# Extra units of a factorization-machine kernel: products from collected columns in SBUF, rows rebuilt for pooling alone

**Profiler page.** How to read it: one execution, slowest core, us unless ns; L and a number is a source line. 1 busy time by engine, 2 the same in 40 slices (tenths; PEclk the granted TensorE clock), 3 DMA queues, 4 the chain that set the end, 5 groups by cost and what they waited for, 6 DMA issues and landing times.

```text
span 199.1 us, 4433 instructions
## 1 busy us (share of the span) xinstructions
PE 166.5 (84%) x1821; PEld 72.6 (36%) x1821; DVE 144.2 (72%) x170; ACT 119.7 (60%) x222; POOL 99.6 (50%) x113
## 2 busy tenths in 40 slices
PE   0441949989989999999999999999999999997800
PEld 0440213224223233434343334434353444796300
DVE  4197056582999939699987999797999969796200
ACT  2001427768687878878877967868767866604400
POOL 2277777777777777777777777776000000000000
PEclk9995588999999999999999999999999999999975
DMA  1041111111111421111511115111012000000000
GB/s 11 7 76 29 29 26 29 28 30 26 26 28 30 63 45 28 29 27 28 80 26 30 26 27 77 31 28 26 8 25 30 0 3 2 3 3 0 0 0 0
DMA packets 17228, 5.09 MB, mean 26 GB/s; under 512 B 15212, under 2 KB 15545, under 8 KB 17209
## 3 DMA queue, kind: packets, MB, share of 16 engines
q0 software_dynamic: 3328, 3.41, 7.5%
q1 hardware_dynamic: 13647, 1.40, 5.5%
q10 hardware_dynamic: 234, 0.01, 0.1%
HBM read 3.77 MB, written 0.00 MB: 19 GB/s over the span
## 4 chain that ended last, share of the span: by engine, by line
PE 56%; POOL 20%; issue 8%; DVE 4%; SPq 2%; DMA 2%; ACT 1%; DVEq 0%
PE z_ps L357 28%; POOL emb L318 20%; PE s_ps L371 15%; PE g_ps L394 5%; PE tr_ps L334 4%; DMA emb<-in_L_rec_emb_table,rows_all 1%; SPq L237 1%; PE z_ps L468 1%; DMA field_base<-field_flat 1%; PE tr_ps L394 1%; PE tr_ps L342 1%; DVE pooled_i L670 1%; PE z_ps L482 1%; SPq L232 1%; DVE pooled L690 1%
## 5 line engine op out<-in xcount | busy, mean ns | idle before, releaser
L318 POOL DMA_INDIRECT emb<-in_L_rec_emb_table,rows_all x104 | 98.5, 947 | 38.2 <-issue 31.4
L520 ACT ACTIVATE hid<-z_ps,att_bias 128x872 f32<-128x872 f32 (+1 forms) x96 | 89.8, 987 | 35.9 <-PE z_ps L357 35.7
L623 DVE TENSOR_TENSOR prod<-tr_ps,emb_t 128x2496 f32<-128x2496 f32 x32 | 88.1, 2754 | 24.9 <-ACT extra_t L499 12.8
L357 PE MATMUL z_ps<-prod,att_w 64*64 64x436 f32 (+1 forms) x768 | 85.2, 557 | 9.4 <-DVE prod L625 8.0
L371 PE MATMUL s_ps<-hid,att_d_slide 128*32 128x325 f32 x512 | 41.7, 443 | 0.0
L357 PEld LDWEIGHTS z_ps<-prod,att_w 64*64 64x64 f32 x768 | 24.4, 135 | 47.1 <-issue 29.5
L371 PEld LDWEIGHTS s_ps<-hid,att_d_slide 128*32 128x32 f32 x512 | 13.4, 109 | 30.9 <-issue 21.1
L491 ACT COPY emb_t<-tr_ps 128x208 f32<-128x208 f32 x32 | 10.8, 339 | 19.4 <-PE tr_ps L334 19.4
L334 PE MATMUL tr_ps<-ident,emb 128*128 128x128 f32 x64 | 13.4, 309 | 3.4 <-DMA emb<-in_L_rec_emb_table,rows_all 3.3
L334 PEld LDWEIGHTS tr_ps<-ident,emb 128*128 128x128 f32 x64 | 6.8, 146 | 19.1 <-issue 18.7
L394 PE MATMUL g_ps<-att_diag,emb 128*64 128x104 f32 x192 | 11.2, 258 | 0.0
(11 more groups left out here) (79 smaller groups left out, 76.9 us busy)
## 6 DMA issues: line engine op xcount, KB each, us to landing
emb<-in_L_rec_emb_table,rows_all POOLq DMA_INDIRECT x104, 2.4
att_diag<-att_compact SPq DMA_DIRECT2D x16, 63.4 KB
w_sb<-in_L_rec_w SPq DMA_DIRECT2D x1, 128.0 KB
w_sb<-in_L_rec_w SPq DMA_DIRECT2D x1, 77.0 KB
field_base<-field_flat SPq DMA_DIRECT2D x4, 0.6 KB
dx_rows<-in_r_dx SPq DMA_DIRECT2D x4, 0.4 KB
b_sb<-in_L_rec_b SPq DMA_DIRECT2D x3, 0.5 KB
sx_raw<-in_r_sx SPq DMA_DIRECT2D x1, 42.2 KB
```

Of the source, the lines that this page charges most:

```text
L318: nc.gpsimd.indirect_dma_start(emb[:, 2 * v + kk, h, :], None, table.rearrange("f v d -> (f v) d"), bass.IndirectOffsetOnAxis(ap=rows_all[ ...
L357: mm = nc.tensor.matmul(z_ps[kk * A:(kk + 1) * A, 2 * (n % 2) + h, 0:width], att_w2[rows, :], cols[rows, kk, lo:lo + width], start=True, s ...
L520: nc.scalar.activation(hid[:, u % HID_RING, :, lo:lo + width], z_ps[:, 2 * (n % 2):2 * (n % 2) + 2, 0:width], ACT.Relu, bias=att_bias[:, : ...
L623: nc.vector.tensor_tensor(slot[:, :, 0:NFULL].rearrange("p x (s i) -> p x s i", i=F), left, right, ALU.mult).then_inc(prod_ready, 1)
```

**Starting point.**

- time, median of 3 (lowest, highest): 200.75 us (200.71, 201.03)
- the profiled execution: 200.88 us, span 199.1 us, mean granted TensorE clock 0.947
- TensorE matmul busy: 166.5 us, 84% of the span
- VectorE busy: 144.2 us, 72%
- ScalarE busy: 119.7 us, 60%
- GpSimd busy: 99.6 us, 50%
- chain that ended last: PE 56%, POOL 20%, issue 8%, DVE 4%

**Computes.**

```python
embeds = emb_table[jnp.arange(F)[None, :], sx]          # B x 26 x 64, gathered
i1, i2 = np.triu_indices(F, k=1)                        # 325 pairs
bi = embeds[:, i1, :] * embeds[:, i2, :]
a = relu(einsum('bpd,da->bpa', bi, att_w_W) + att_w_b)
scores = einsum('bpa,ao->bpo', a, att_d_W) + att_d_b
w = softmax(scores, axis=1)
att_out = sum(w * bi, axis=1)
x = concatenate([att_out, dx], axis=-1)
mu, var = mean(x, axis=0), mean((x - mu) ** 2, axis=0)
x = (x - mu) * rsqrt(var + EPS) * bn_gamma + bn_beta
x = relu(x @ w1 + b1); x = relu(x @ w2 + b2); x = relu(x @ w3 + b3)
out = sigmoid(x @ wf + bf)
```

**Modification.** An extra unit is no longer turned. ScalarE copies its columns from `extra_t` straight to `emb_t` (`spread_spare`, two copies, where `stage` stood; `extra_stage` and the extra unit's `spread` go), and VectorE multiplies two views of `emb_t`. Its rows are still rebuilt, now straight from `extra_t`: for each of two halves and each of four samples one product with the identity, 26 output partitions in a column tile of their own; only the pooling reads them. The waits follow: pooling waits for the rows, the turn two units later for the copy that empties the bank. All else, the places included, stays.

```diff
@@ tables @@
-            TURN_AT[v] = (v // 2 - 1, "P" if v in EXTRA_AT else "T")
-        TURN_AT[NU - 1] = (NPOS - 2, "E")
+            TURN_AT[v] = (v // 2 - 1, "T")
+        for v in EXTRA_AT:
+            TURN_AT.pop(v, None)
+
+        SPARE_AT = {v: (v // 2 - 2, "E") for v in EXTRA_AT}
+        SPARE_AT[NU - 1] = (NPOS - 2, "T")
         UNTURN_AT = {v: (v // 2 - 1, "T") for v in EXTRA_AT}
         UNTURN_AT[EXTRA_AT[0]], UNTURN_AT[NU - 1] = (2, "P"), (NPOS - 2, "P")
-        STAGE_AT = {v: (v // 2 - 2, "E") for v in EXTRA_AT}
-        STAGE_AT[NU - 1] = (NPOS - 2, "T")
@@ TensorE @@
             def turn(v):
-                if v in EXTRA_AT:
-                    pe.wait_ge(rows_back, EXTRA_AT.index(v) + 1)
-                else:
-                    pe.wait_ge(gathered[MAIN_AT.index(v)], 2 * H * 16)
-                if v >= 2:
+                m = MAIN_AT.index(v)
+                pe.wait_ge(gathered[m], 2 * H * 16)
+                if v - 2 in EXTRA_AT:
+                    pe.wait_ge(rows_back, EXTRA_AT.index(v - 2) + 1)
+                elif v >= 2:
...
             def unturn(v):
-                pe.wait_ge(staged, EXTRA_AT.index(v) + 1)
+                n = EXTRA_AT.index(v)
+                pe.wait_ge(extra_ready, NEEDS[n] + 1)
                 pe.wait_ge(prod_ready, (v - 1) * 2)
+                s, x = divmod(n, UE)
                 for kk in range(2):
-                    last = nc.tensor.transpose(tr_ps[v % 2][:, kk * 128:(kk + 1) * 128],
-                                               extra_stage[:, kk, :, :].rearrange("p c j -> p (c j)"), ident[:, :])
+                    for c in range(C):
+                        last = nc.tensor.matmul(tr_ps[v % 2][Q * c:Q * c + F, kk * 128:(kk + 1) * 128],
+                                                extra_t[:, s, c, (2 * x + kk) * F:(2 * x + kk + 1) * F], ident[:, :],
+                                                start=True, stop=True)
                 last.then_inc(unturned, 1)
@@ ScalarE @@
-            def stage(v):
+            def spread_spare(v):
                 n = EXTRA_AT.index(v)
                 act.wait_ge(extra_ready, NEEDS[n] + 1)
-                if n > 0:
-                    act.wait_ge(unturned, n)
                 s, x = divmod(n, UE)
                 src = extra_t[:, s, :, 2 * x * F:2 * (x + 1) * F].rearrange("p c (k j) -> p k c j", j=F)
-                nc.scalar.copy(extra_stage[:, :, :, 0:F], src).then_inc(staged, 1)
+                dst = emb_t[:, v, :, :].rearrange("p (k c) j -> p k c j", c=C)
+                nc.scalar.copy(dst[:, :, :, 0:F], src).then_inc(extra_spread, 1)
+                nc.scalar.copy(dst[:, :, :, F:FW], src[:, :, :, 0:FW - F]).then_inc(extra_spread, 1)
@@ VectorE @@
             def products(v):
-                dve.wait_ge(emb_t_ready, (v + 1) * 2)
-                if v not in EXTRA_AT:
+                if v in EXTRA_AT:
+                    dve.wait_ge(extra_spread, (EXTRA_AT.index(v) + 1) * 2)
+                else:
+                    dve.wait_ge(emb_t_ready, (MAIN_AT.index(v) + 1) * 2)
                     dve.wait_ge(extra_ready, MAIN_AT.index(v) + 1)
...
-                t = tr_ps[v % 2][:, :]
-                left = bass.AP(t.tensor, t.offset, [list(t.ap)[0], [Q, X], [0, NDELTA], [1, F]])
+                t, step = (emb_t[:, v, :, :], FW) if v in EXTRA_AT else (tr_ps[v % 2][:, 0:X * Q], Q)
+                part = list(t.ap)[0]
+                left = bass.AP(t.tensor, t.offset, [part, [step, X], [0, NDELTA], [1, F]])
+                left_half = bass.AP(t.tensor, t.offset, [part, [step, X], [1, F // 2]])
...
@@ VectorE, order of the units @@
-                for v in [v for v in range(1, NU) if TURN_AT[v][0] == p]:
+                for v in [v for v in range(1, NU) if (UNTURN_AT if v in EXTRA_AT else TURN_AT)[v][0] == p]:
```

More of the change, by code:

```diff
@@ L106, in afm_kernel @@
         extra_t = sb("extra_t", [128, NS, C, KM * SPARE])
-        extra_stage = sb("extra_stage", [128, 2, C, Q])
         emb_t = sb("emb_t", [128, NU, X, FW])
@@ L148, in afm_kernel @@
         extra_ready = sem("extra_ready")
-        staged = sem("staged")
+        extra_spread = sem("extra_spread")
         unturned = sem("unturned")
@@ L279, in _ @@
                 if b == 0:
-                    sp.wait_ge(zeros_made, 6)
+                    sp.wait_ge(zeros_made, 5)
                 elif b > 1:
@@ L380, in pool_batch @@
                 pe.wait_ge(diag_ready, (b + 1) * 16 * C)
+                if 2 * q + 1 in EXTRA_AT:
+                    pe.wait_ge(rows_back, EXTRA_AT.index(2 * q + 1) + 1)
                 if q == 0:
@@ L385, in pool_batch @@
                 elif q == 12:
-                    pe.wait_ge(prod_ready, NU * 2)
+                    pe.wait_ge(rows_back, NS * UE)
                 else:
@@ L424, in at_place @@
                 for v in at(TURN_AT, p, place):
-                    if UNTURN_AT.get(v) == (p, place):
-                        unturn(v)
                     turn(v)
                 for v in at(UNTURN_AT, p, place):
-                    if TURN_AT[v] != (p, place):
-                        unturn(v)
+                    unturn(v)
                 for q in POOL_AT.get((p, place), ()):
@@ L487, in spread @@
             def spread(v):
-                act.wait_ge(turned, v + 1)
+                act.wait_ge(turned, MAIN_AT.index(v) + 1)
                 src = tr_ps[v % 2][:, 0:X * Q].rearrange("p (x j) -> p x j", j=Q)
@@ L533, in at_place @@
                     spread(v)
-                    if v not in EXTRA_AT:
-                        spread_extra(v)
+                    spread_extra(v)
                 for v in at(UNTURN_AT, p, place):
                     rows_again(v)
-                for v in at(STAGE_AT, p, place):
-                    stage(v)
+                for v in at(SPARE_AT, p, place):
+                    spread_spare(v)
             for i in range(2, NS * H):
@@ L543, in _ @@
             nc.scalar.preload_act_table(ACT.Exp)
-            act.wait_ge(zeros_made, 5)
+            act.wait_ge(zeros_made, 4)
             spread(0)
@@ L605, in _ @@
             nc.vector.memset(prod[:, :, :, NPAIR:CS], 0.0).then_inc(zeros_made, 1)
-            nc.vector.memset(extra_stage[:, :, :, F:Q], 0.0).then_inc(zeros_made, 1)
             nc.vector.memset(att_diag[:, :, :, :, :], 0.0).then_inc(zeros_made, 1)
             def products(v):
-                dve.wait_ge(emb_t_ready, (v + 1) * 2)
-                if v not in EXTRA_AT:
+                if v in EXTRA_AT:
+                    dve.wait_ge(extra_spread, (EXTRA_AT.index(v) + 1) * 2)
+                else:
+                    dve.wait_ge(emb_t_ready, (MAIN_AT.index(v) + 1) * 2)
                     dve.wait_ge(extra_ready, MAIN_AT.index(v) + 1)
@@ L625, in products @@
                 nc.vector.tensor_tensor(slot[:, :, NFULL:NPAIR],
-                                        t[:, 0:X * Q].rearrange("p (x j) -> p x j", j=Q)[:, :, 0:F // 2],
-                                        e[:, :, F // 2:F], ALU.mult).then_inc(prod_ready, 1)
+                                        left_half, e[:, :, F // 2:F], ALU.mult).then_inc(prod_ready, 1)
             def maxima(b):
```

**Predicted.** GpSimd's gathers, then from 65 us TensorE, were taken to bound the kernel. Per unit minus 0.37, minus 0.22, plus 0.48 to 0.58 us; over five units 0.3 saved: 200.45 us, range 199.9 to 201.3.

**Outcome.** Slower: a run takes 1.8% more time than it did.

The changed kernel takes 204.44 us (204.06 to 204.50, 4 runs) where the kernel before takes 200.80 us beside it: ratio 1.0181, 95% interval 1.0167 to 1.0195. It is slower by 3.64 us. The profiled execution took 204.42 us, span 202.6 us, mean granted clock 0.955 (before: 0.947), so the clock did not fall.

The account below looks back on a forecast made before the run.

Parts of the forecast that it names:

- The gather has room: At the 64th gather: it lands at about 90.0 us, its turn runs at 90.71, so TensorE may get 0.7 us ahead.
- The way to slower: Six VectorE products of 2.75 us, both factors from SBUF, may stall GpSimd's gathers: 201.5 to about 203 us; slower 0.18.
- full stall: Gathers stall entirely while the first such VectorE product runs, where gathers set the time: about 203 us; a partial one 201.5.
- TensorE's price per product group: Eight fp32 products of 128 columns on four column tiles, per extra unit on TensorE: 0.48 to 0.58 us.
- A saving of 0.3 us over five units: On TensorE's chain: 0 to 0.11 us saved per extra unit, 0 to 0.6 over five, the first's saving being lost.
- off the path: ScalarE's three copies becoming two, and VectorE's earlier product of an extra unit, were claimed not to affect the time.

**Why the prediction was wrong.**

The main cause of the outcome: a VectorE product that reads both factors from SBUF holds up GpSimd's gather. A gather that starts under such a product lasts 2.35 to 3.33 us instead of 0.94. In the kernel before the gathers set the pace up to 62.5 us and are only 0.7 us ahead of TensorE at 90 us, so two such waits push everything behind them by 4.0 us. With the left factor read from PSUM again (stale numbers there, the same work) and the rest of the change kept, the kernel took 0.9997 of the time before; with both factors in SBUF and the rest of the change left out, 1.0153; the change itself, 1.0181. In all these products both SBUF factors come from the same tile, `emb_t`; that two different tiles do the same is not shown.

Step by step:

- **"The gather has room" was the step that failed.** The forecast counted 0.7 us between the landing of the 64th gather (90.0 us) and its turn (90.71 us), and took the gathers as a clock that nothing disturbs. In the changed kernel the 64th gather starts at 92.17 us instead of 87.54 us: two gathers grew by 2.36 and 2.39 us, 4.75 us in all, and the stream had begun 0.07 us earlier. Its rows land at 94.66 us, 4.63 us later than before; 0.7 us of that went into the room, and the turn runs at 94.70 us, 3.99 us late. A turn beside it had been done while TensorE waited (0.44 us of turns left on the chain where there were 0.59), and the end is 3.62 us late, beside 3.64 us by the times.
- **The way to slower was named, and under-weighted.** The forecast gave the mechanism (six products of 2.75 us with both factors from SBUF may hold up the gathers), but 0.18 as the chance of slower, and about 203 us for a full stall, since only the first such product was counted. The second, of unit 13, costs too: its 2.39 us meet only 0.7 us of room. At the forecast's own price of a full stall, 2.2 us (203 less 200.8), two stalls less the room give 204.5 us; with the measured 2.36 and 2.39 us it is 200.8 + 4.75 - 0.7 = 204.9 us, less what TensorE won back. The range ended at 201.3 us.
- **Nothing in the trace of before spoke for or against it.** There, VectorE's large products over the gathers all had one factor in PSUM, and the gathers beneath them took 0.94 to 0.98 us. A calm row shows the calm of its own operands only. The Trainium skill, SBUF — State Buffer, section "Who interferes with whom", says that "a DVE instruction with two SBUF inputs contends with a GpSimd instruction that reads SBUF", the second input coming through a read interface that the two engines share. This case's traces agree for the gathers: 3.30 us under a product of two SBUF factors, 0.94 us under the same product with one factor in PSUM. By that rule, since a gather here reads its row numbers (`rows_all`) from SBUF, the forecast would have been slower.
- **TensorE's price per product group held; what it saved was a little less than forecast.** Eight fp32 products of 128 columns on four column tiles take 0.57 us in the chain. The forecast scaled the scores' group of eight products of 325 columns (1.23 us): 0.48 us by columns alone, 0.58 us with 0.15 us for a group's start taken out first, and the second fits. With the 0.22 us of the two transposes that they replace and the 0.37 us of the dropped turn, that is 0.02 us saved per unit where the unturn stands behind a main unit's turn. At unit 31 it does not: there 0.57 replaces 0.37 and 0.37 falls away, 0.17 us saved. From the turn at 94.70 us, the first hidden-layer products behind it run 3.84 us late and the end 3.62 us late, so 0.22 us were won back, at the four extra units (19, 25, 29, 31) that lie behind the gathers' part of the chain. A saving of 0.3 us over five units was forecast; with the gathers undisturbed the times can't tell what was saved from none.
- **ScalarE's copies and the new waits cost nothing that the times show**; the forecast had put them off the path. With them and without the two SBUF factors the ratio was 0.9997 (0.9984 to 1.0010).
- **Where a wait falls decides what it costs.** With both factors in SBUF for the extra units 19, 25, 29 and 31 alone, in the kernel before, gathers of 3.03 and 2.71 us appear and the ratio is 1.0006 (0.9987 to 1.0025): from 99 us on the gathered rows lie at least 2.7 us ahead of their turns in the kernel before, and the wait of 2.09 us at unit 19 left 0.4 us of that. By difference, the products of units 7 and 13 make the loss.
- **How the wait works.** With the product cut into four instructions of 624 elements the gathers beneath grew by 0.64 us at most and the ratio was 1.0028. Every held gather, under a whole product or a part, ended 0.81 to 0.82 us after the end of the one large product or part that it had met, while VectorE went on with the next instruction. So GpSimd gets its turn between two VectorE instructions even when they follow without a pause. The Trainium skill, SBUF — State Buffer, section "SBUF: two separate sides", says that whichever of the two instructions starts first gets the shared pair of ports for the whole instruction. Where VectorE was first, these 0.81 to 0.82 us agree with that.

**What to carry to other kernels.**

Before an operand of a VectorE instruction is moved from PSUM to SBUF, look at what GpSimd does at that time: if it generates gathers there, the cost shows on GpSimd's rows and not on VectorE's. Price such a wait at every place where it falls, with the room that the gathered data have there, instead of at the first alone. If the operand must be in SBUF, shorter instructions bound the wait: four for one took the loss from 1.8% to 0.3% here. In a kernel where GpSimd's gathers lie far ahead of their use, the wait may cost nothing, as it did for the later units.

**What the runs showed of the hardware.**

- A gather that started 0.03 us after such a product began ran at its usual 0.94 us, and the next one waited. The changed kernel's timeline:

```profile
107.24 2.82 DVE L630 TENSOR_TENSOR prod<-emb_t 128x2496 f32<-128x2496 f32 x1
...
107.27 0.94 POOL L318 DMA_INDIRECT emb<-in_L_rec_emb_table,rows_all  x1 [0.30 <-issue]
108.52 2.35 POOL L318 DMA_INDIRECT emb<-in_L_rec_emb_table,rows_all  x1 [0.30 <-issue]
```

  The product itself took 2.82 us instead of 2.75 here, so perhaps it was VectorE that waited a moment; this is a reading of one row, not tested. With the product in four instructions, a gather that started 0.04 us after the first of them was held (1.58 us), so which of two such close starts goes first can't be told from these rows.
- A held gather ended 0.81 to 0.82 us after the end of the large product or part that it met: four times in the changed kernel (55.77 against 54.95 us at unit 7), six times with both factors in SBUF in the kernel before, eight times with the product in four. The small product of 104 elements behind it, also from two SBUF factors, did not hold it any longer. So only about 0.13 us of a gather's 0.94 us lie ahead of the point at which it is held.
